# A graph attention layer: mask-term sums in alternate PSUM banks, and unit products in three gaps of TensorE in graph 0

**Trace summary.** How to read it: one execution, slowest core, us unless ns; L and a number is a source line. 1 busy time by engine, 2 the same in 40 slices (tenths; PEclk the granted TensorE clock), 3 DMA queues, 4 the chain that set the end, 5 groups by cost and what they waited for, 6 DMA issues and landing times.

```text
span 512.6 us, 15680 instructions
## 1 busy us (share of the span) xinstructions
PE 409.4 (80%) x6560; PEld 398.1 (78%) x6560; DVE 457.8 (89%) x701; ACT 442.6 (86%) x539; POOL 412.3 (80%) x234
## 2 busy tenths in 40 slices
PE   7749899698978699777977879786987998768930
PEld 7639898698877699776976879786987898768930
DVE  4386989998999989999999999999899989996895
ACT  2399899999999899979999899998999999986202
POOL 3199999999997876978689577989999899999401
PEclk9668999988997889978999889989999898888975
DMA  7663769167413743256512863127612062200021
GB/s 135 167 252 31 118 200 196 43 60 238 161 43 61 115 202 124 86 49 168 194 49 84 85 248 125 43 51 91 244 74 85 4 248 83 82 2 3 1 84 41
DMA packets 14898, 55.99 MB, mean 109 GB/s; under 512 B 1648, under 2 KB 2544, under 8 KB 10736
## 3 DMA queue, kind: packets, MB, share of 16 engines
q1 hardware_dynamic: 12656, 46.62, 24.2%
q0 software_dynamic: 2176, 8.39, 16.8%
HBM read 75.71 MB, written 4.46 MB: 156 GB/s over the span
## 4 chain that ended last, share of the span: by engine, by line
DVE 41%; ACT 19%; issue 18%; PE 14%; POOL 5%; DVEq 1%; ACTq 0%; POOLq 0%
ACT g L602 15%; DVE g L729 11%; PE mps L527 8%; DVE sumg L733 7%; POOL g L388 4%; PE acc L506 3%; DVE xp L838 3%; DVE xp L841 2%; DVE stats L882 2%; DVE agg L875 2%; DVE summ L858 2%; PE acc L429 2%; DVE num L857 2%; ACT xn L636 2%; DVE summ L748 1%
## 5 line engine op out<-in xcount | busy, mean ns | idle before, releaser
L388 POOL TENSOR_SCALAR g<-s1bc,bigs 128x1024 uint8<-128x1024 f32 x164 | 350.4, 2136 | 40.7 <-PE acc L506 16.1
L602 ACT ACTIVATE g<-s1bc,bigs 128x1024 fp8e4<-128x1024 f32 x340 | 358.5, 1142 | 0.0
L506 PE MATMUL acc<-xp,g 128*128 128x102 bf16 x4096 | 215.7, 216 | 40.1 <-DVE sumg L733 21.5
L506 PEld LDWEIGHTS acc<-xp,g 128*128 128x128 fp8e4 x4096 | 209.4, 100 | 44.1 <-issue 43.5
L729 DVE TENSOR_TENSOR g<-g,mask 128x2048 uint32<-128x2048 uint32 x64 | 154.5, 2414 | 10.6 <-POOL g L388 7.0
L527 PE MATMUL mps<-xp,mask 128*128 128x136 bf16 x1536 | 127.3, 248 | 29.3 <-DVE summ L748 29.3
L527 PEld LDWEIGHTS mps<-xp,mask 128*128 128x128 fp8e4 x1536 | 122.2, 105 | 31.3 <-issue 31.2
L372 POOL TENSOR_TENSOR rs<-var,minus_half 128x8 f32<-128x8 f32 x16 | 40.0, 2498 | 44.1 <-DVE var L895 32.9
L733 DVE TENSOR_REDUCE sumg<-acc 128x272 f32<-128x816 f32 x64 | 63.8, 997 | 0.2
L644 ACT ACTIVATE agg<-agg,shift,rs 128x128 f32<-128x128 f32 x60 | 23.9, 484 | 24.5 <-POOL shift L376 24.5
L830 DVE TENSOR_TENSOR xp<-fps,xp 128x1024 f32<-128x1024 f32 x16 | 18.8, 1218 | 5.8 <-PE fps L493 5.6
(11 more groups left out here) (72 smaller groups left out, 290.4 us busy)
## 6 DMA issues: line engine op xcount, KB each, us to landing
s1bc<-s_rows SPq DMA_DIRECT2D x32, 1024.0 KB, 6.4
adj<-in_adj_dram POOLq DMA_DIRECT2D x8, 1024.0 KB, 13.9
x_res<-in_x_dram SPq DMA_DIRECT2D x9, 512.0 KB, 3.9
x_ln<-in_x_dram SPq DMA_DIRECT2D x7, 512.0 KB, 5.6
out_dram<-x_res SPq DMA_DIRECT2D x7, 512.0 KB, 2.8
out_dram<-x_res SPq DMA_DIRECT2D x2, 256.0 KB, 2.0
s_rows<-sT SPq DMA_DIRECT2D x8, 32.0 KB, 5.7
w_sb<-in_L_gnn_W_dram SPq DMA_DIRECT2D x1, 64.0 KB, 3.6
```

The costliest lines, as they stand in the source:

```text
L388: pool.tensor_scalar(gu8[:, h % NG, j, :], s1bc[:, h, :], BIG, bigs2[p][:, j, h:h + 1], ALU.mult, ALU.add).then_inc(gen_pool, 1)
L506: last = nc.tensor.matmul(acc[h % 2][:, t, 0:CP].rearrange("p (a c) -> p a c", a=PARTS), g8[:, h % NG, j, t * P:(t + 1) * P], xp16[p][:, j ...
L602: nc.scalar.activation(g8[:, h % NG, j, :], s1, ACT.Relu, bias=bigs2[p][:, j, h:h + 1], scale=BIG, saturate=False).then_inc(gen_act, 1)
```

**Timings so far.**

| What | us |
|---|---|
| Median of 3 runs (513.54 to 515.83) | 515.38 |
| Profiled execution, and its span | 514.41, 512.6 |
| VectorE busy (89%) | 457.8 |
| ScalarE busy (86%) | 442.6 |
| GpSimd busy (80%) | 412.3 |
| TensorE busy (80%) | 409.4 |
| 1,536 mask-term matmuls (L527), busy | 127.3 |
| TensorE idle ahead of L527 until summ was written (L748), 15 times | 29.3 |
| The 48 matmuls of the quarter at 191.02 us | 3.71 |
| Chain that ended last: VectorE, ScalarE, issue, TensorE | 41%, 19%, 18%, 14% |
| Mean granted clock of TensorE, of full speed | 0.895 |

**Reference program.**

```python
h  = relu(layernorm(x))
Wh = (h @ W).reshape(B, N, H, D)
e  = leaky_relu(s1[:, :, None] + s2[:, None] + edge_emb[adj], 0.2)   # s1 = Wh.a1, s2 = Wh.a2
alpha = softmax(where(adj == 0, -1e9, e), axis=2)
out = x + elu(layernorm(einsum('bijh,bjhd->bihd', alpha, Wh)) * gamma + beta)
```

**Change tried.** Quarter q is summed in bank q % 2, its two tiles side by side in columns 0 to 135 and 136 to 271. Quarter q then waits until quarter q-2 is read, and quarter 1 waits for no read. Besides, TensorE runs 6, 3 and 4 more products of two 128x128 unit matrices in graph 0: before the transpose of the scores, before the broadcast of the largest score, and before the node values. They write to a PSUM tile that isn't in use then.

```diff
+        def mterm_bank(q):
+            return mps[:, q % 2, 0:2 * H * V].rearrange("p (c w) -> p c w", c=2)
...
-            for _ in range(WARM):
-                nc.tensor.matmul(acc_flat[1][:, 0:P], ident[:, :], ident[:, :], start=True, stop=True)
+
+            def unit_products(k):
+                for _ in range(k):
+                    nc.tensor.matmul(acc_flat[1][:, 0:P], ident[:, :], ident[:, :], start=True, stop=True)
+
+            unit_products(WARM)
...
-                if q:
-                    pe.wait_ge(summ_done, b * T + 2 * q)
+                if q > 1:
+                    pe.wait_ge(summ_done, b * T + 2 * (q - 1))
...
-                            last = nc.tensor.matmul(mps[:, c, 0:H * V].rearrange("p (h c) -> p h c", h=H),
+                            last = nc.tensor.matmul(mterm_bank(q)[:, c, :].rearrange("p (h c) -> p h c", h=H),
...
             scores(0)
+            unit_products(6)
             score_rows(0)
+            unit_products(3)
             largest(0)
+            unit_products(4)
             pe.wait_ge(expo_step, 2)
             pe.wait_ge(sT_done, 1)
             node_values(0, 0, T // 2)
...
-                v.tensor_scalar(lone[:, 2 * q:2 * q + 2], mps[:, :, DH], 0.0, None, ALU.is_equal).then_inc(lone_done, 1)
+                v.tensor_scalar(lone[:, 2 * q:2 * q + 2], mterm_bank(q)[:, :, DH], 0.0, None, ALU.is_equal).then_inc(lone_done, 1)
...
-                                           mps[:, c, 0:H * V], ALU.mult, ALU.add).then_inc(summ_done, 1)
+                                           mterm_bank(q)[:, c, :], ALU.mult, ALU.add).then_inc(summ_done, 1)
```

More of the change, by code:

```diff
@@ L512, in mterm @@
             def mterm(b, p, q):
-                if q:
-                    pe.wait_ge(summ_done, b * T + 2 * q)
+                if q > 1:
+                    pe.wait_ge(summ_done, b * T + 2 * (q - 1))
                     if is_first(b) and q == T // 4:
                         pe.wait_ge(mask_done, 2 * K)
-                else:
+                elif not q:
                     pe.wait_ge(mask_done, (b + (1 if is_first(b) or is_last(b) else 2)) * K)
```

**Forecast.** The prediction took the middle graphs to be bound mostly by VectorE, ScalarE close behind, with one loop through TensorE's quarters between them. It summed 515.4 - 7.5 + 0.5 = 508.4 us and predicted 508.5 us, range 502.5 to 514.0 us.

**Outcome.** Change in run time: -1.4%.

The change takes 507.94 us (four runs, 506.68 to 508.23) against 514.68 us on the same chip (513.54 to 515.83). The ratio is 0.9864, with a 95% interval from 0.9833 to 0.9895: faster by 1.4%, 5 to 9 us. The profiled execution took 507.81 us with a span of 506.0 us, where it was 512.6 us before.

What follows compares the result with a forecast made beforehand.

Steps and rivals of the forecast that it cites:

- the early start: Mask term: with alternate banks quarter 1 follows head 3 at once, about 3.6 us sooner; 7 to 8 us off the end.
- the 13 products of unit matrices in graph 0: TensorE, graph 0: they delay the score rows but may speed the node values; counted as plus 0.5 us.
- Nearly all of VectorE's 11.1 us of waits for the quarters should go: Mask term: eight VectorE waits, 11.1 us over the run, nearly all vanish because quarter 1 starts about 3.6 us sooner.
- its instance: Timeline example: TensorE idles 3.62 us, the quarter takes 5.50 us against 3.71 for another, VectorE then waits 1.34 us.
- Some of it comes back as waits for ScalarE's tiles: Middle graphs: some of VectorE's 11.1 us returns as waits for ScalarE's tiles of g, leaving 7 to 8 us.
- The prediction's reason for counting less than 11.1 us: ScalarE has little idle time away from the run's ends, so some wait returns for its tiles; 7 to 8 us counted.
- the delay of the score rows: Graph 0: six unit products delay the transpose of the scores about 1.1 us, passed on to GpSimd's first tile.
- the node values would run at a better clock: TensorE, graph 0: the node values, 3.79 us for 16 records, may give back 1 to 2 us.
- GpSimd sets the pace there: At the node values in graph 0 GpSimd, not TensorE, sets the pace, so the prediction counts plus 0.5 us.

Runs made afterwards that it cites:

- the held-back quarter: Alternate banks without the unit products of graph 0, plus 12 unit products ahead of quarter 1 in graphs 1 to 5; 505.11 us, ratio 0.9829 against the kernel before.

**Why the prediction was right, and where its terms were not.**

**The main cause.** The mask term of a graph is summed in four quarters (two tiles of targets each). TensorE had to wait for VectorE's read of one quarter before it could sum the next, because both used the same two PSUM banks. In graphs 2 to 4 this made TensorE so late that it set the length of each graph. With the banks alternating, and nothing else changed, the kernel took 504.8 us against 514.9. With the whole change but the old wait kept, it took 516.1 us, as long as with the products of unit matrices alone (515.8), and nothing was gained. So the early start is the cause, and the layout only allows it. In graph 3 quarter 1 ended 5.70 us after VectorE's first read of quarter 0 before, and the graph took 59.60 us. Kernels in which it ended at 4.75, 3.63 and 0.86 us took 58.64, 57.45 and 57.33 us: about one for one down to 3.6 us, and next to nothing below. (The Trainium skill, PSUM — Partial Sum Buffer, section PSUM bank collisions raise a hardware error, says that two engines may not access one bank in the same partitions at the same time, whichever columns they touch; by that rule an early start needs the other bank. No run here tried it without.)

**The forecast of 508.5 us was met (507.9), but by two errors that cancelled, and that was luck.** The prediction counted 7 to 8 us for the early start and 0.5 us against it for the 13 products of unit matrices in graph 0. The early start brought about 10 us (514.9 to 504.8), and the products cost about 3 us of that (504.8 to 507.9).

**"Nearly all of VectorE's 11.1 us of waits for the quarters should go": right.** All eight waits are gone. In graph 2, which the prediction took as its instance, quarter 1 started 2.84 us ahead of the first read of quarter 0 instead of 0.95 us behind it.

**"Some of it comes back as waits for ScalarE's tiles": right, but too little, and a term was missing.** VectorE's waits for tiles of g rose from 9.7 us (7.0 + 2.7) to 22.3 us (15.0 + 7.3), more than the 11.1 us that left. By the sum of these waits alone there would be no gain. Nor do they fall where the gain is: half of the 11.1 us (5.7) stood in the last graph, where 3.8 us came back as waits for tiles of g (0.5 to 4.3 us) and the stretch to the end became 1.5 us shorter; graphs 2 to 4 held 2.7 us of it and became 6.4 us shorter. What the prediction took as fixed was VectorE's work: it fell from 457.8 to 452.2 us, nearly all of it in the 64 instructions (mask_g) that and the 0/1 matrix g with the mask (154.5 to 149.0 us). In the middle of the run, from graph 1 to graph 7, VectorE was busy for 328.39 us before and 323.20 us after, so 5.2 of the 6.9 us by which that stretch became shorter are VectorE's busy time and 1.7 us its idle time. (With the old order and the gap filled it was busy for 327.64 us, with the banks and the held-back quarter 323.86.) This sum doesn't say which caused which: the filled gap made the same stretch 4.5 us shorter with 0.75 us less work of VectorE.

Why the instructions got shorter can be read from the traces, though no run tested it alone. Most of them take 2.28 us, some 2.6 to 3.2; the one that follows the values took 3.16 us in graph 3 before and 2.28 us after. Before, 13 took more than 2.5 us. Each of these began while a tile of g of GpSimd, 1.11 to 1.14 us long, was running, and took as much longer than 2.28 us as that tile still had to run, less 0.14 us. After, only 4 did (5 with the banks alone, 12 with the old order and the gap filled). So VectorE now comes into the middle of a running tile of GpSimd less often. GpSimd's tiles of g took longer, 365.2 us in place of 350.4, and had the room for it, because the 16.1 us that GpSimd waited for TensorE's products of g are gone. (The Trainium skill, SBUF — State Buffer, section Who interferes with whom, says that a VectorE instruction with two SBUF inputs contends with a GpSimd instruction that reads SBUF, and that the order of issue decides which of them is held up. The trace agrees with it: the longest of these instructions is 0.9 us over 2.28, less than the 1.11 us that the shortest of GpSimd's tiles take.)

**How much was the clock?** Before, quarter 1 of graphs 1 to 5 came after TensorE had stood idle for 1.7 to 3.7 us, and its 48 products took 4.7 to 5.5 us; in the longest of these stretches, in graph 2, the granted clock was 0.53 of 2.4 GHz, so mostly at the 1.2 GHz level. In the change it is 1.00 there and they take 3.71 us. With the old order kept and the gap filled with 12 products that nobody reads, in graphs 1 to 5 only, the quarter took 3.71 us as well and the kernel took 510.2 us: about half of what the banks bring. The other half needs a quarter that doesn't wait for the read: about 1.2 us in each of graphs 2 to 4, and 2.0 us in the last graph, which had no such products. And how early hardly matters: with alternate banks and the same 12 products ahead of quarter 1 the kernel took 505.1 us, the same as without them.

**Graphs 1 and 6 gain nothing.** In graph 1 VectorE lost its 1.39 us wait for quarter 1 and got two waits of 2.22 and 1.07 us for ScalarE's tiles instead (60.37 us before, 60.45 after). The prediction's reason for counting less than 11.1 us holds there, but graphs 2 and 3 gave more than their waits for quarter 1 (2.9 us where VectorE's wait was 1.34, and 2.3 us where it was 0.60): there it was TensorE's lateness as a whole that set the length.

**The unit products: the term that was too small.** The prediction priced the delay of the score rows at 1.1 us, and then took half of it off because the node values would run at a better clock. Both halves of that happened: the transpose came 1.3 us later, and the node values took 1.95 us instead of 3.79. But the second half is not on the path. GpSimd's first tile waits for the score rows, written to DRAM and loaded back, and it came 1.9 us later (25.75 to 27.62), or 2.2 us later than with the banks alone (25.46). VectorE's first instruction that ands g with the mask then waited 2.29 us for GpSimd. The prediction had itself said that GpSimd sets the pace there, and still credited TensorE's gain. Doubling the products delayed the transpose by another 1.4 us, but not GpSimd (27.51 us), and cost nothing more (507.7 us). So the price isn't a price per product: it goes with GpSimd's first tile, and about 1 us more comes up in graph 4, for a reason that stays open. In three traces with the transpose at 17.2 to 17.8 us that tile comes at 25.0 to 25.8 us; in five with it at 18.9 to 20.5 us the tile comes at 27.5 to 28.0 us. A part of the delay isn't the products' own time, and the prediction had nothing for it: started later, the write of the rows met a 16 KB load of instructions, and its last share ran only behind that (22.20 us, where the rest had run by 21.20). That made the write 1.7 us longer, of which the load behind it won back 1.1 (4.2 us from issue to landing, where it took 5.3 before the change). With the products doubled the load of instructions came earlier and missed the write. No run moved that load alone, so its share of the price stays open.

**What to carry to other kernels.**

When a producer and a consumer pass results through one buffer, look at how late the producer may be before the consumer feels it. Past that point each microsecond of lateness costs one, and short of it none, so half a remedy (here filler for the clock) can bring half the gain, and more than enough brings nothing more. Don't size a removed wait by its length alone: other waits take its place, and the instructions themselves can get shorter; lengths of the whole period from trace to trace show the sum. And before putting in filler for the clock, ask whether it stands in front of a result that goes out by DMA: here it made TensorE faster and the kernel 3 us slower. A transfer that starts later can also meet another one; look for it in the trace's packets, queue by queue.

**What the runs showed of the hardware that was not expected.**

- Twelve products of unit matrices (2.90 us), ahead of quarter 1 in graphs 1 to 5, kept TensorE's clock up behind them: the quarter took 3.71 us at a granted clock of 1.00 in all five graphs. Without them TensorE stood idle there and the quarter took 4.67 to 5.50 us, at granted clocks of 0.53 to 0.70. That was enough to move the whole kernel by 1%.
- The start of graph 0 differs from trace to trace with the same code there. In the profiled run of the kernel with the filled gap, which has no products in graph 0, the clock was at 0.55 through the score products (3.31 us, against 1.96 us at 1.00 in the kernel with the banks alone), the transpose came at 18.86 us and GpSimd's first tile at 27.98 us. That run took 512.59 us, the longest of its four (508.82 us the shortest).
- One 16 KB packet of instructions can hold up a small write. The way of 32 KB of score rows to DRAM, up to the first load of them, took 1.8 us in five traces and 3.3 to 3.6 us in three, with the same write and the same load. In the three, and in none of the five, an instruction packet (q8) ran while the write was under way, from 20.8 to 21.0 us on for 0.9 to 1.2 us; the write's last four row packets ran right behind it, and its last completion signal came 1.1 us after that packet's end. (The Trainium skill, DMA: Bandwidth & Descriptors, section Latency and other measured facts, gives 0.2 us for an access to HBM on average and 2 us at high load. A high load of HBM isn't what these traces show: 15 of the write's 16 completion signals came within 1.8 us in the slow ones too.)
